# Cross attention: the 56th candidate from a mean threshold, a count, a sinking pass and four rounds

**Profiler page.** One profiled execution on the slowest core, in us unless ns is written; L12 is line 12 of the kernel. 1 busy time (PEld: TensorE's weight loads), 2 busy tenths in 40 slices (PEclk: granted clock), 3 DMA queues, 4 the chain that ended last, 5 costly groups with the idle time before them and its releaser, 6 DMA issues.

```text
span 1628.6 us, 24345 instructions
## 1 busy us (share of the span) xinstructions
PE 1116.6 (69%) x5360; PEld 852.3 (52%) x5424; DVE 1322.4 (81%) x6445; ACT 986.3 (61%) x1732; POOL 595.3 (37%) x277
## 2 busy tenths in 40 slices
PE   5796176566667557566675765666745789999987
PEld 2452065566556546555565655555723445555564
DVE  5545999999999999999999999999658645544545
ACT  5325677777677767767677677776412367775331
POOL 0400365555556556556565555555502000000000
PEclk9987555555555555555555555555559789999968
DMA  7024000000000000000000000000000121110002
GB/s 297 0 69 140 22 10 12 19 10 10 15 15 10 12 19 10 10 20 10 10 15 15 10 11 19 10 10 1 1 1 1 58 69 44 43 43 9 1 1 52
DMA packets 34531, 46.38 MB, mean 28 GB/s; under 512 B 5186, under 2 KB 27252, under 8 KB 33652
## 3 DMA queue, kind: packets, MB, share of 16 engines
q1 hardware_dynamic: 34420, 45.32, 8.5%
HBM read 36.39 MB, written 8.91 MB: 28 GB/s over the span
## 4 chain that ended last, share of the span: by engine, by line
DVE 61%; PE 24%; issue 8%; ACT 3%; DMA 1%; SPq 1%; DVEq 1%; POOL 0%; POOLq 0%; another core or an unknown queue 0%; ACTq 0%
DVE work L1351 16%; DVE work L1373 12%; DVE work L1363 10%; DVE work L1418 9%; DVE work L1428 5%; PE wide L464 5%; PE bank L727 5%; PE wide L457 3%; PE wide L717 2%; PE bank L736 2%; DVE work L1372 1%; PE bank L447 1%; PE bank L570 1%; PE wide L708 1%; DVE work L1422 1%
## 5 line engine op out<-in xcount | busy, mean ns | idle before, releaser
L558 PE MATMUL wide<-ident,work 128*128 128x128 f32 x1024 | 246.8, 421 | 354.2 <-ACT yT L985 340.1
L1167 POOL TENSOR_TENSOR work<-work 128x1024 f32<-128x1024 f32 x128 | 272.4, 2128 | 534.7 <-ACT work L975 368.4
L558 PEld LDWEIGHTS wide<-ident,work 128*128 128x128 f32 x1024 | 207.1, 229 | 380.5 <-ACT yT L985 322.6
L570 PEld LDWEIGHTS bank<-vB,yT 128*128 128x128 f32 x2048 | 348.6, 264 | 20.1 <-issue 15.7
L570 PE MATMUL bank<-vB,yT 128*128 (+1 forms) x2048 | 335.9, 316 | 0.0
L1174 POOL TENSOR_TENSOR work<-work 128x1024 f32<-128x1024 f32 x128 | 299.5, 2361 | 1.5 <-DVE work L1428 1.5
L1351 DVE MAX8 work<-work 128x8 f32<-128x64 f32 x2048 | 265.0, 206 | 0.0
L1363 DVE MAX8 work<-work 128x8 f32<-128x128 f32 x896 | 210.7, 274 | 0.0
L1373 DVE MATCH_REPLACE8 work<-work 128x128 f32<-128x128 f32 x768 | 204.6, 271 | 0.0
L985 ACT ACTIVATE yT<-wide 128x512 f32<-128x512 f32 x256 | 144.7, 590 | 76.6 <-PE wide L558 76.6
L960 ACT ACTIVATE work<-work 128x1024 f32<-128x1024 f32 x128 | 145.8, 1146 | 33.4 <-DVE work L1372 33.4
(11 more groups left out here) (244 smaller groups left out, 1498.4 us busy)
## 6 DMA issues: line engine op xcount, KB each, us to landing
work<-bk_dram SPq DMA_DIRECT2D x64, 96.0 KB
bk_dram<-work SPq DMA_DIRECT2D x8, 384.0 KB, 5.6
work<-bq_dram SPq DMA_DIRECT2D x64, 48.0 KB
work<-dq_dram SPq DMA_DIRECT2D x64, 48.0 KB
work<-dk_dram SPq DMA_DIRECT2D x64, 48.0 KB
vB<-in_ctxV SPq DMA_DIRECT2D x1, 2176.0 KB, 8.8
ctxT<-in_ctxT SPq DMA_DIRECT2D x1, 2048.0 KB, 17.8
work<-bk_dram SPq DMA_DIRECT2D x32, 64.0 KB
```

The lines of the kernel that those rows point to most:

```text
L558: last = nc.tensor.transpose(wide[2][:, kt * P:(kt + 1) * P], b_z[:, n % 4, kt * P:(kt + 1) * P], ident[:])
L570: last = nc.tensor.matmul(bank[j % 2][:, k * V1:(k + 1) * V1], b_pT[:, k, kt * P:(kt + 1) * P], vB[:, bass.ds((i * 2 + j // 2) * (CTB * V1 ...
L1167: nc.gpsimd.tensor_tensor(b_z[:, n, :], b_x[:, 2 * j + k, :], b_m[:, k, :], ALU.mult).then_inc(sem("b_z"), 1)
```

**Starting point.**

| | before |
|---|---|
| time, median of 3 | 1630.07 us (1629.47 to 1630.36) |
| span of the profiled execution | 1628.6 us |
| VectorE (DVE) busy | 1322.4 us, 81% of the span |
| TensorE (PE) busy | 1116.6 us, 69% |
| ScalarE (ACT) busy | 986.3 us, 61% |
| GpSimd (POOL) busy | 595.3 us, 37% |
| share of DVE in the chain that ended last | 61% |

**Task.**

```python
B, S, D, H, K_TOP = (2, 512, 256, 16, 64)       # the context has 1024 positions
scores = jnp.einsum('bhqa,bhka->bhqk', q, k) * SCALE
soft = jax.nn.softmax(scores, axis=-1)
vals, idx = jax.lax.top_k(soft, K_TOP)
hard = jnp.zeros_like(soft).at[b_i, h_i, q_i, idx].set(vals)
w = hard / (hard.sum(axis=-1, keepdims=True) + 1e-09)
e = jnp.einsum('bhqv,bhva->bhqa', w, v)
```

**Patch.** The 56th candidate is found in another way. The largest candidate of a row and the mean of the 16 blocks' third largest are taken with two reductions; the mean is a threshold, and one pass per tile marks and counts the candidates that reach it (c0). A second pass per tile, with the marks and the candidates as its two inputs, lowers ("sinks") the marked candidates by 2^100, so that the eight largest of the rest are ranks c0+1 to c0+8. Four rounds of MAX8, with three of MATCH_REPLACE8 between them, write these into a list of 37 values (five copies of the threshold ahead of 32 found), and one short instruction per tile picks the list's element whose rank is 56. The largest count is kept beside the smallest, and both set the flag.

```diff
+SUNK = 2.0 ** 100
+RANK = K_TOP - 8
+ROUNDS = 4
+OVER = 5
+LIST = OVER + 8 * ROUNDS
...
-            def b_rounds(cut):
-
-                for r in range(NTOP - 1):
-                    m8 = b_m8 if r else b_top8
-                    found = [0, 0]
-                    for k in range(2):
-                        after(cut[k])
-                        ins = nc.vector.max(m8[:, k, :], b_cand[:, k, :])
-                        if r == NTOP - 2:
-                            ins.then_inc(sem("b_top56"), 1)
-                        else:
-                            found[k] = stepped(ins)
-                    if r < NTOP - 2:
-                        for k in range(2):
-                            after(found[k])
-                            if r == 0 and k == 1:
-                                nc.vector.tensor_scalar(b_neg, b_top8[:, :, 0], -1.0, None, ALU.mult).then_inc(sem("b_cand"), 1)
-                            cut[k] = stepped(nc.vector.match_replace(b_cand[:, k, :], m8[:, k, :], b_cand[:, k, :], MARK))
+            def b_rounds(there):
+
+                ranked = b_cand.rearrange("p k (n r) -> p k n r", r=8)
+                after(max(there))
+                nc.vector.tensor_reduce(b_neg, ranked[:, :, :, 0], AX.X, ALU.max, negate=True).then_inc(sem("b_cand"), 1)
+                total = stepped(nc.vector.tensor_reduce(b_sum3, ranked[:, :, :, 2], AX.X, ALU.add))
+                after(total)
+                guess = stepped(nc.vector.tensor_scalar(b_list[:, :, 0:OVER], b_sum3.unsqueeze(2).broadcast_to([P, 2, OVER]),
+                                                        1.0 / NBLK, None, ALU.mult))
+                above, cut, found = [0, 0], [0, 0], [0, 0]
+                for k in range(2):
+                    after(guess)
+                    above[k] = stepped(nc.vector.tensor_scalar(b_mask[:, k, :], b_cand[:, k, :], b_list[:, k, 0:1], 0.0,
+                                                               ALU.is_ge, ALU.add, accum_out=b_c0[:, k:k + 1]))
+                for k in range(2):
+                    after(above[k])
+                    cut[k] = stepped(nc.vector.scalar_tensor_tensor(out=b_cand[:, k, :], in0=b_mask[:, k, :], scalar=-SUNK,
+                                                                    in1=b_cand[:, k, :], op0=ALU.mult, op1=ALU.add))
+                for r in range(ROUNDS):
+                    eight = b_list[:, :, OVER + 8 * r:OVER + 8 * r + 8]
                     for k in range(2):
                         after(cut[k])
+                        found[k] = stepped(nc.vector.max(eight[:, k, :], b_cand[:, k, :]))
+                    if r < ROUNDS - 1:
                         for k in range(2):
                             after(found[k])
+                            cut[k] = stepped(nc.vector.match_replace(b_cand[:, k, :], eight[:, k, :], b_cand[:, k, :], MARK))
+                for k in range(2):
+                    after(found[k])
+                    ins = nc.vector.scalar_tensor_tensor(out=b_hit[:, k, :], in0=ranks[:], scalar=b_c0[:, k:k + 1],
+                                                         in1=b_list[:, k, :], op0=ALU.is_equal, op1=ALU.mult,
+                                                         accum_out=b_edge[:, k:k + 1])
+                ins.then_inc(sem("b_top56"), 1)
...
                     stepped(nc.vector.tensor_tensor(b_least, b_least, b_cnt[:, j1 % 2, :], ALU.min))
+                    stepped(nc.vector.tensor_tensor(b_most, b_most, b_cnt[:, j1 % 2, :], ALU.max))
...
-            nc.vector.tensor_scalar(b_bad, b_least, float(SC - K_TOP), None, ALU.is_lt).then_inc(sem("b_bad"), 1)
+            link(nc.vector.tensor_scalar(b_far, b_most, float(SC - K_TOP + 8), None, ALU.is_gt))
+            nc.vector.scalar_tensor_tensor(out=b_bad, in0=b_least, scalar=float(SC - K_TOP), in1=b_far,
+                                           op0=ALU.is_lt, op1=ALU.max).then_inc(sem("b_bad"), 1)
```

More of the change, by code:

```diff
@@ L185, in decoder @@
         b_cand = b.take(2, NBLK * 8)
-        b_top8 = b.take(2, 8)
-        b_m8 = b.take(2, 8)
+        b_mask = b.take(2, NBLK * 8)
+        b_list = b.take(2, LIST)
+        b_hit = b.take(2, LIST)
+        b_sum3 = b.take(2)
+        b_c0 = b.take(2)
+        b_edge = b.take(2)
+        b_most = b.take(2)
+        b_far = b.take(2)
         b_f8 = b.take(2, 8)
@@ L286, in decoder @@
         below = sb("below", [P, 8])
+        ranks = sb("ranks", [P, LIST])
         def wait(eng, name, value):
@@ L314, in _ @@
             for n, ap in (("ident", ident), ("blockmask", blockmask), ("headmask", headmask),
-                          ("causal", causal), ("below", below)):
+                          ("causal", causal), ("below", below), ("ranks", ranks)):
                 sp.dma_start(ap[:], t[n]).then_inc(sem("const_loaded"), 16)
@@ L466, in tokens_out @@
                 return last
-            pe.wait_ge(sem("const_loaded"), 16 * 14)
+            pe.wait_ge(sem("const_loaded"), 16 * 15)
             pe.wait_ge(sem("ones_set"), 1)
@@ L893, in _ @@
             nc.scalar.activation(sd[:], var[:], ACT.Sqrt).then_inc(sem("a_norm"), 1)
-            act.wait_ge(sem("const_loaded"), 16 * 14)
+            act.wait_ge(sem("const_loaded"), 16 * 15)
             copy_T(0, "scale1")
@@ L963, in b_signs @@
             def b_signs(i, j):
-                act.wait_ge(sem("b_top56"), i * 8 + (2 * j + 2))
+                act.wait_ge(sem("b_top56"), i * 4 + (j + 1))
                 for k in range(2):
-                    ins = nc.scalar.activation(b_te[:, k:k + 1], b_m8[:, k, 7:8], ACT.Exp, bias=b_neg[:, k:k + 1])
+                    ins = nc.scalar.activation(b_te[:, k:k + 1], b_edge[:, k:k + 1], ACT.Exp, bias=b_neg[:, k:k + 1])
                 ins.then_inc(sem("b_te"), 1)
@@ L1261, in _ @@
             rms_scale(xin, 1)
-            dve.wait_ge(sem("const_loaded"), 16 * 14)
+            dve.wait_ge(sem("const_loaded"), 16 * 15)
             nc.vector.tensor_scalar(negident[:], ident[:], -1.0, None, ALU.mult)
@@ L1428, in b_slot @@
                         nc.vector.match_replace(b_z[:, n, :], b_g8[:, k, :], b_z[:, n, :], 0.0).then_inc(sem("b_final"), 1)
+            nc.vector.memset(b_most, 0.0)
             link(nc.vector.memset(b_least, float(SC)))
@@ L1807 @@
         "below": np.broadcast_to(np.arange(SC - K_TOP, SC - K_TOP + 8, dtype=np.float32), (P, 8)).copy(),
+        "ranks": np.broadcast_to(np.arange(RANK + OVER - 1, RANK - 8 * ROUNDS - 1, -1, dtype=np.float32), (P, LIST)).copy(),
         "scale1": col("L0_attn_scale1"), "scale2": col("L0_attn_scale2"), "conv1_b": col("L0_attn_conv1_b"),
```

**Outcome.** New time over old: 1.0926, so slower.

The changed kernel takes 1781.16 us (median of 4, 1780.32 to 1781.84) against 1630.21 us for the kernel before: a ratio of 1.0926, 95% interval 1.0911 to 1.0942, or 151 us more. It lies inside the stated range and on the side that was forecast, 63 us above the predicted 1718 us.

A forecast was written before the change was run, and what follows sets the result against it. VectorE was taken to bound the stage; 0.6 us a slot saved, against 1.7 and 0.2 us of waits, made about 1.3 us more, about 85 us over 64 slots: 1718 us, range 1630 to 1830.

The forecast's parts named there:

- VectorE bounds the stage, so the search counts 64 times: In the changed stage: VectorE is busy 919.5 of 960 us, so a gain or loss in the search comes out 64 times.
- the sinking pass waits for GpSimd: In each slot's search: ready near 615.75 while GpSimd's first subtraction runs until about 617.45, so 1.7 us lost.
- I hold one wait a slot for likelier: In the sinking passes: one wait of 1.7 us per slot, rather than another 2.3 us lost between the passes in most slots.
- the 5.25 us of the sum: The new search chain of a slot without waits, added up from estimated instruction times, against 5.91 us before.
- the case of two waits: GpSimd's next subtraction slips between the two sinking passes: another 2.3 us lost in most slots, about 1820 us.
- 0.6 us a slot saved without waits, 37 us in all: In the search of each slot: the new chain with the second count comparison, before any wait, saves this much.
- the strongest case on the other side: A two-input pass over 128 columns does not wait, or GpSimd's work shifts away: about 1593 us; chance of faster 0.18.

**Why the prediction was right in its direction and short in its size.**

**The main cause.** The changed kernel is slower (1781.16 us against 1630.21) because in an ordinary slot each of the two sinking passes, which read two tensors from SBUF, waits until the GpSimd subtraction that is running is over. The passes take 230.2 us in all; without a wait, at 0.48 us a pair, they would take 31. With nothing changed but the place of the marks (PSUM in place of SBUF) the kernel took 1603.58 us: 177.6 us less than the changed kernel and 26.2 us less than the kernel before. The 151 us are this 177.6 less that 26.2.

**Right: VectorE bounds the stage, so the search counts 64 times.** The stage grew by 146.7 of the span's 149.8 us, and every kernel that shortened the search shortened the program.

**Right: the sinking pass waits for GpSimd.** The prediction inferred it from a two-element instruction that had taken 1.32 us in place of 0.17, and a two-input one that had taken 2.29 us in place of 0.14. The changed kernel and three edits of it bear it out. The pair of passes took 4.23 us, with the marks in PSUM 0.48, and with GpSimd's subtraction cut to half its columns 2.07. As one pass over both tiles it took 1.89. The Trainium skill, page "SBUF — State Buffer", section "Who interferes with whom", says the same: a VectorE instruction with two SBUF inputs contends with a GpSimd instruction that reads SBUF, and the one that starts later is blocked entirely; by that page the counting pass, which also writes out an accumulator, is free of it. The traces agree on both: 277 to 2445 ns for the sinking pass, 341 to 347 ns for the counting pass beside the same subtractions.

**The step that was mis-sized: "I hold one wait a slot for likelier".** The sum let the sinking passes of a slot wait once, for 1.7 us. In an ordinary slot there are two waits: the first pass waits for the rest of the running subtraction, then GpSimd's next one starts before the second pass, which waits for that too (2.43 us in place of 0.28; such a second pass stands in 47 of the 64 slots, about 100 us in all). The sinking pair of an ordinary slot waits 3.75 us (4.23 less 0.48), and over all slots it is 3.1 us a slot (230.2 less 31, over 64) where 1.7 had been put.

**A second size was wrong the other way, so the miss of only 63 us is partly luck.** A slot with one wait was priced at 1.3 us more than before. In the kernel with one pass over both tiles, which waits once a slot, a slot took 16.1 us where an ordinary one had taken 15.17 before: 0.9 us more. The search without its waits is shorter than the 5.25 us of the sum: in the changed kernel's ordinary slot it takes 5.04 us (8.79 less 3.75). And in one slot of four, which VectorE starts about 1 us late, the change cost only 0.9 us (17.40 to 18.33): there the sinking pair waits only 1.6 us (2.06 less 0.48), because the instruction that makes the mean has already waited out the first subtraction, and the kernel before had paid a wait on its own small instruction too (1.32 us). The kernel with one pass over both tiles took 1655.50 us, 25.7 us above the kernel before, where the prediction had put one wait at 88 (1718 less 1630); but it also has no late slot, so this is not the price of the one wait alone. The prediction had named the case of two waits and its price, 1820 us, which was 39 us too high for the same reason: an ordinary slot grew by 3.0 us (15.17 to 18.19), where that case had 3.6.

**Right in its order: 0.6 us a slot saved without waits, 37 us in all.** Without its waits the search of an ordinary slot is about 0.9 us shorter than before (5.04 against 5.91), less 0.07 for the second comparison of counts. With the sinking marks in PSUM and the sum for the mean there too, the kernel took 1586.17 us, 43.6 us under the kernel before. These 43.6 us are not a clean measure of the 37: the pick at the end still waited in most slots (405 ns in the mean against 239 in the changed kernel), and in the late slots the wait of the small instruction of the kernel before is gone as well. So the cheaper search was real, and the strongest case on the other side, a pass that does not wait, came about as soon as one of its inputs left SBUF.

**Open.** What makes VectorE start one slot in four about 1 us late, in the kernel before and in every other but the one with the single sinking pass, was not tried; the profile names only a remote event. The late slots are 14, each the first in a round of the kernel's loop, whose body holds four slots. Nor do the runs show which property makes the one-input instruction for the mean wait, where the counting pass (341 to 347 ns) and MAX8 over 128 columns (266 to 286 ns in the changed kernel), also from SBUF to SBUF, do not.

**What to carry to other kernels.**

Before an instruction is moved to a cheaper form, look at what GpSimd does at that moment: here an instruction with two inputs in SBUF, and a plain tensor_scalar from SBUF to SBUF, each cost up to a whole GpSimd subtraction (2445 and 2375 ns at most, in place of 277 and 172), and the profile booked the wait as busy time. The spread of lengths of one line (shortest, median, longest) shows it at once. The marks in PSUM took 178 us off the changed kernel, one sinking pass in place of two 126 us.

**What the runs showed of the hardware.**

The two sinking passes, back to back on VectorE, did not pass in one gap of GpSimd's: in the changed kernel GpSimd's next subtraction started in between, at 697.96, and the second pass ran from 698.08 to 700.51 beside it. Where GpSimd had no subtraction left, the second pass took 0.28 us. The short waits matter as well: with the marks in PSUM, the pick of 37 columns, which had never waited in the changed kernel (229 to 252 ns), came 0.3 us too early in ordinary slots, and cost about 16 us over the stage.
